# Replicated rows for a recommendation tower: sixteen DRAM blocks per chunk, and xrep in four transfers to 128 partitions

**Profiler page.** How to read it: one execution, slowest core, us unless ns; L and a number is a source line. 1 busy time by engine, 2 the same in 40 slices (tenths; PEclk the granted TensorE clock), 3 DMA queues, 4 the chain that set the end, 5 groups by cost and what they waited for, 6 DMA issues and landing times.

```text
span 521.7 us, 4539 instructions
## 1 busy us (share of the span) xinstructions
PE 487.6 (93%) x1476; PEld 278.4 (53%) x1476; DVE 407.0 (78%) x378; ACT 242.6 (46%) x304; POOL 387.2 (74%) x246
## 2 busy tenths in 40 slices
PE   0277899999999999999999999999999999999998
PEld 0034465555555565655555565656555555555452
DVE  1245899979897998989797989889897979796700
ACT  2233545545455456554454555465544545553402
POOL 6715888979788878889797888888897878555610
PEclk9989999999999999999999999999999999999799
DMA  7697979595969889695959698895959796991000
GB/s 220 168 230 187 225 199 270 157 263 148 245 148 243 194 219 227 188 230 162 222 135 258 158 248 183 209 225 163 235 139 237 181 255 149 238 220 56 1 0 0
DMA packets 28345, 96.96 MB, mean 186 GB/s; under 512 B 6433, under 2 KB 11777, under 8 KB 20130
## 3 DMA queue, kind: packets, MB, share of 16 engines
q1 hardware_dynamic: 24226, 95.63, 73.8%
q0 software_dynamic: 4096, 1.06, 1.8%
HBM read 95.09 MB, written 1.57 MB: 185 GB/s over the span
## 4 chain that ended last, share of the span: by engine, by line
PE 81%; DMA 6%; POOL 5%; DVE 3%; issue 3%; ACT 1%; SPq 0%; DVEq 0%
PE y L478 37%; PE y L468 11%; PE y L457 10%; PE y L455 10%; PE y L441 8%; POOL gathered L282 4%; DMA x_rows<-gathered 2%; DMA gathered<-table,idx 2%; DMA rot<-x_rows 2%; PE h L536 1%; PE z_psum L512 1%; DVE z_whole L347 1%; DVE z_plain L347 1%; PE z_psum L505 1%; PE z_psum L531 1%
## 5 line engine op out<-in xcount | busy, mean ns | idle before, releaser
L298 POOL TENSOR_TENSOR z_low<-z_whole,z_high 128x1024 fp32r<-128x1024 f32 x97 | 228.7, 2387 | 49.1 <-ACT z_high L551 48.9
L478 PE MATMUL y<-z_plain,w_plain 128*128 128x512 f32 x512 | 241.9, 595 | 2.8 <-DVE z_plain L347 2.8
L347 DVE TENSOR_TENSOR z_plain<-xrep,h 128x1024 f32<-128x1024 f32 x128 | 155.3, 1213 | 35.0 <-ACT h L548 32.7
L551 ACT ACTIVATE z_high<-z_whole 128x1024 fp32r<-128x1024 f32 x97 | 102.4, 1055 | 137.8 <-DVE z_whole L347 137.8
L282 POOL DMA_INDIRECT gathered<-table,idx x128 | 131.8, 1029 | 36.9 <-issue 36.6
L478 PEld LDWEIGHTS y<-z_plain,w_plain 128*128 128x128 f32 x512 | 96.8, 189 | 80.1 <-issue 69.9
L455 PE MATMUL y<-z_high,w_high 128*128 128x512 f32 x256 | 126.1, 493 | 1.7 <-ACT z_high L551 1.7
L347 DVE TENSOR_TENSOR z_whole<-xrep,h 128x1024 f32<-128x1024 f32 x97 | 117.5, 1213 | 0.0
L457 PE MATMUL y<-z_high,w_low 128*128 128x512 f32 x256 | 100.8, 394 | 0.0
L468 PE MATMUL y<-z_low,w_high 128*128 128x512 f32 x256 | 96.5, 478 | 0.2 <-POOL z_low L298 0.2
L441 PE MATMUL y<-z_plain,w_sb 128*128 128x512 f32 x128 | 61.8, 625 | 26.4 <-DVE z_plain L340 26.4
(11 more groups left out here) (30 smaller groups left out, 130.9 us busy)
## 6 DMA issues: line engine op xcount, KB each, us to landing
xrep<-x_rows SPq DMA_DIRECT2D x128, 512.0 KB, 14.3
rot<-x_rows SPq DMA_DIRECT2D x32, 512.0 KB, 5.8
rot<-x_rows SPq DMA_DIRECT2D x16, 256.0 KB, 3.1
gathered<-table,idx POOLq DMA_INDIRECT x128, 8.5
rest_rot<-x_rows SPq DMA_DIRECT2D x16, 128.0 KB, 2.2
z_whole<-w SPq DMA_DIRECT2D x2, 512.0 KB, 5.5
w_plain<-w SPq DMA_DIRECT2D x2, 512.0 KB, 6.4
x_rows<-gathered SPq DMA_DIRECT2D x16, 64.0 KB, 1.5
```

The source lines that it names most:

```text
L298: nc.gpsimd.tensor_tensor(out=z_low[:, no % SPLIT_RING, :, :], in0=z_whole[:, whole_no[layer, c, k] % WHOLE_RING, :, :], in1=z_high[:, no ...
L347: return nc.vector.tensor_tensor(out=to, in0=xrep[:, c % 2, UNIT * k:UNIT * (k + 1), :], in1=h[layer - 1][:].unsqueeze(1).to_broadcast([P, ...
L478: last = nc.tensor.matmul(y_of(layer, c)[:], w_plain[layer][:, j, t, :], z_plain[:, no % PLAIN_RING, t, :], start=k + t == 0, stop=False)
L551: return nc.scalar.activation(dst, src, ACT.Copy)
```

**Old kernel.**

| what | before |
|---|---|
| median of 3 runs | 521.91 us |
| profiled execution, its own time | 524.66 us |
| its span in the profile | 521.7 us |
| TensorE busy (PE) | 487.6 us, 93% |
| VectorE busy (DVE) | 407.0 us, 78% |
| ScalarE busy (ACT) | 242.6 us, 46% |
| GpSimd busy (POOL) | 387.2 us, 74% |
| DMA moved | 96.96 MB, mean 186 GB/s |
| the SyncE queue's packets | 73.8% of 16 engines' span |
| VectorE's waits for rot | 27.9 us in 20 waits |
| VectorE's waits for xrep | 2.1 and 1.9 us, once each |

**Computes.**

```python
e = jnp.stack([tbl_0[ids[:, 0]], ..., tbl_31[ids[:, 31]]], axis=1)   # 512 x 32 x 16
x0 = h = e
for i in range(3):
    z = (x0[:, :, None, :] * h[:, None, :, :]).reshape(B, F * G, E)
    y = relu(einsum('oc,bce->boe', Ws[i], z) + bs[i][None, :, None])
    if i != 2:
        x_keep, h = y[:, :64, :], y[:, 64:, :]
    else:
        x_keep = h = y
    xs.append(x_keep)
z = sum(concatenate(xs, axis=1), axis=2)
h = concatenate([z, dense_ctx], axis=1)
h = maximum(h @ W_top1 + b_top1, 0.0)
h = maximum(h @ W_top2 + b_top2, 0.0)
y = h @ W_top3
```

**Change tried.** A chunk's gathered rows are also stored in `x0_blocks`: 16 blocks in DRAM, 8 with fields 0 to 15 and 8 with fields 16 to 31, each of 32 KB. The four transfers of xrep read them, 8 partitions from each block. The blocks are stored right after the rows, ahead of rot in the queue; xrep waits for them, and so does the next use of the gather buffer.

```diff
--- before.py
+++ after.py
@@ -42,6 +42,12 @@
 LAG = 2
 LOW_LAG = 3
 XREP_PARTS = 4
+
+
+
+
+BLOCKS = 16
+COPIES = BLOCKS // 2
 
 
 def kind_of(layer, c, k, chunks):
@@ -62,6 +68,7 @@
     assert chunks >= 4 and batch <= COLS
     assert tiles1 == 2 * PSUM_RING and tiles2 <= 2
 
+    x0_blocks = nc.dram_tensor("x0_blocks", (chunks, BLOCKS, CROSS_TILES * COLS), F32, kind="Internal").ap()
     x0_dram = nc.dram_tensor("x0_rows", (chunks, ROWS, COLS), F32, kind="Internal").ap()
 
 
@@ -172,6 +179,7 @@
         idx_ready = sem("idx_ready")
         rows_gathered = [sem("rows_gathered_a"), sem("rows_gathered_b")]
         x0_stored = [sem("x0_stored_a"), sem("x0_stored_b")]
+        blocks_stored = [sem("blocks_stored_a"), sem("blocks_stored_b")]
         rest_loaded = sem("rest_loaded")
         rot_loaded = [sem(f"rot_loaded{k}") for k in range(UNITS0)]
         xrep_loaded = [[sem(f"xrep_loaded_{'ab'[u]}{q}") for q in range(XREP_PARTS)] for u in range(2)]
@@ -223,6 +231,12 @@
                 rows = x0_dram[c].rearrange("f (s n) -> (f s) n", s=QUARTER)
                 sp.dma_start(rows[0:P, :], gathered[:, u, :]).then_inc(x0_stored[u], 16)
                 sp.dma_start(rows[P:ROWS * QUARTER, :], gathered[0:P // 2, u, :]).then_inc(x0_stored[u], 16)
+                for half in range(2):
+                    piece = gathered[HALF * half:HALF * (half + 1), u, :]
+                    blocks = x0_blocks[c, COPIES * half:COPIES * (half + 1), :]
+                    sp.dma_start(blocks.rearrange("b (r n) -> r b n", r=HALF),
+                                 piece.unsqueeze(1).to_broadcast([HALF, COPIES, LOOKUPS * EMB])
+                                 ).then_inc(blocks_stored[u], 16)
 
             def load_rot(c):
                 sp.wait_ge(x0_stored[c % 2], 32 * (c // 2 + 1))
@@ -244,6 +258,7 @@
 
             def load_xrep(c):
                 u = c % 2
+                sp.wait_ge(blocks_stored[u], 32 * (c // 2 + 1))
                 if c >= 2:
                     sp.wait_ge(plain_made, plains_to[2, c - 2])
                     sp.wait_ge(split_made, splits_to[2, c - 2])
@@ -251,12 +266,11 @@
 
 
                 for q in range(XREP_PARTS):
-                    for half in range(2):
-                        row = CROSS_TILES * half + per * q
-                        win = x0_dram[c][row:row + 1, :]
-                        src = bass.AP(tensor=win.tensor, offset=win.offset, ap=[[0, HALF], [1, per * COLS]])
-                        dst = xrep[HALF * half:HALF * (half + 1), u, per * q:per * (q + 1), :]
-                        sp.dma_start(dst.rearrange("p j n -> p (j n)"), src).then_inc(xrep_loaded[u][q], 16)
+                    win = x0_blocks[c][0:1, per * COLS * q:per * COLS * (q + 1)]
+                    src = bass.AP(tensor=win.tensor, offset=win.offset,
+                                  ap=[[CROSS_TILES * COLS, BLOCKS], [0, P // BLOCKS], [1, per * COLS]])
+                    sp.dma_start(xrep[:, u, per * q:per * (q + 1), :].rearrange("p j n -> p (j n)"),
+                                 src).then_inc(xrep_loaded[u][q], 16)
 
             for c in range(chunks):
                 store_x0(c)
@@ -279,6 +293,7 @@
                 u = c % 2
                 if q == 0 and c >= 2:
                     pool.wait_ge(x0_stored[u], 32 * (c // 2))
+                    pool.wait_ge(blocks_stored[u], 32 * (c // 2))
                 nc.gpsimd.indirect_dma_start(
                     out=gathered[:, u, q * EMB:(q + 1) * EMB], out_offset=None, in_=table,
                     in_offset=bass.IndirectOffsetOnAxis(ap=idx[:, c, q:q + 1], axis=0),
@@ -378,7 +393,7 @@
                 dve.wait_ge(h_ready[layer - 1], 2 * (c + 1))
                 for k in range(UNITS):
                     if layer == 1 and k % (UNITS // XREP_PARTS) == 0:
-                        dve.wait_ge(xrep_loaded[c % 2][k // (UNITS // XREP_PARTS)], 32 * (c // 2 + 1))
+                        dve.wait_ge(xrep_loaded[c % 2][k // (UNITS // XREP_PARTS)], 16 * (c // 2 + 1))
                     make_unit(layer, c, k)
                     if k >= LAG and kind_of(layer, c, k - LAG, chunks) == "D":
                         make_low(layer, c, k - LAG)
```

**Outcome.** The kernel now needs 1.8% more time.

| | before | after |
|---|---|---|
| median | 523.04 us (4 runs) | 533.62 us (4 runs, 528.91 to 534.02) |
| ratio, 95% interval | | 1.0184 (1.0140 to 1.0228) |
| span of the profiled execution | 521.7 us | 531.8 us |
| TensorE busy | 487.6 us | 491.1 us |
| DMA moved | 96.96 MB | 105.37 MB |

What follows compares the result with a forecast made beforehand. Past the start TensorE was taken to bound the kernel, at the start a chain of transfers. 522 us plus 7 us for two block stores at the start, nothing for later chunks, gave 529 us, range 517 to 547.

Steps and rivals of the forecast that it cites:

- The price of a store: One chunk's blocks, 64 pieces of 512 bytes per DMA engine at 37 to 73 ns: 2.3 to 4.7 us, say 3.5.
- The term for the start: Chunk 0's blocks ahead of xrep and chunk 1's ahead of rot lie on the starting chain: 2 x 3.5 = 7 us.
- The term for the steady part: Later chunks: 3.5 us of slack in chunk 7 just absorbs the store; at 4.7 us, 17 us more over 14 chunks.
- No gain from separate blocks: xrep's reads: about the same rate per busy engine, so reading one row many times does not look slow; no gain counted.
- The strongest rival: Separate blocks let xrep's 4 MB be read 7 us faster, chunk 1's store and rot come no later: 521 us; no own chance.

**Why the sum came out near, although two of its terms were wrong.**

**The main cause, shown.** The stores of blocks stand in SyncE's one queue ahead of rot, the load for the products of layer 0. With the same stores issued there but never read the kernel took 530.23 us (ratio 1.0143); with them issued behind rot, 523.95 us (1.0036). So 1.07 points of the 1.84% lie in their place alone. The rest is two small parts: 0.36% that stays with the unread stores behind rot, where they still add load and now delay xrep, the load for layers 1 and 2; and 0.39% for xrep's new way of reading, measured with xrep read in the new form from the table and no store at all. The three add up to 1.82; that they add is an observation, and their intervals are 0.3 to 0.4 points to either side. With one store alone, chunk 0's, and xrep of every chunk reading it, the kernel lost 0.66% (0.21 to 1.10), which fits the 0.39% within the intervals. The Trainium skill, "DMA: Bandwidth & Descriptors", section "Queues, rings and completion order", says that SyncE owns one ring on each DMA engine and that descriptors are consumed in ring order. By that rule rot comes later by what stands ahead of it, and the traces agree: from the row store to the end of VectorE's second layer-0 product it is 14.27 us with the stores ahead of rot and 12.73 with the same stores behind it.

**Direction and range held.** Slower by over 1% was given 0.55, the time 529 us in a range of 517 to 547; it came out at 533.62, ratio 1.0184. That it came so near is luck in part: of 7 us forecast for the start 1.8 came, and of nothing forecast for the chunks behind it 7.4.

**The price of a store lay in its range, below the 3.5 us used.** It was forecast at 2.3 to 4.7 us per chunk from the gather's packets. With the stores unread and ahead of rot the queue's packets took 0.808 x 529.0 = 427 us of 16 engines against 385 before: 42 us over 16 chunks, 2.65 us each, or 41 ns for each of the 64 pieces that one engine moves. With the same stores behind rot it was 0.802 x 522.1 = 419 us: 2.1 us each, or 33 ns.

**What was not foreseen is that half of it is hidden.** The forecast set the whole price against rot. On average the second layer-0 product came only 1.4 us later after the row store (14.15 against 12.74). Rot waits for the row store to land and then needs time to begin: by the packets of the trace its first one starts 3.29 us after the row store's issue in the kernel before, and 4.69 in the kernel after (means over chunks 2 to 15). So of the blocks' 2.65 us some 1.25 are hidden in the time that rot needs in any case. The wait for the landing alone does not hide them: when rest_rot is issued, only about a sixth of their packets have begun. The rest shows on SyncE, where issuing rest_rot and the first rot takes 0.93 and 1.11 us in chunk 7 instead of 0.31 and 0.55.

**The term for the start was wrong.** It put two whole stores, 7 us, on the chain of the first chunks. TensorE's layer 0 of chunk 1 began 1.8 us later (53.72 against 51.93). Chunk 0's blocks delayed its xrep by 1.9 us (issued at 21.32 against 19.40), and with it the store of chunk 1's rows by 1.8; nearly all of chunk 1's own blocks moved while SyncE waited for that row store, and its rot took no longer (7.69 against 7.84 us).

**The term for the steady part was wrong the other way.** The prediction read 3.5 us of slack in chunk 7, from the end of VectorE's second layer-0 product to TensorE's use of it, and let nothing through unless the blocks took 4.7 us. They took 2.65, and the 14 chunks between lost 7.4 us. There were two errors in that slack. First, it compared the product with its own matmul, but VectorE works in order, and a later consumer is tighter: the first split product of layer 2 is ready 4.55 us after the layer-0 product, and TensorE wants that 5.05 us after the chunk's first layer-0 matmul (229.93 - 224.88 in the kernel before). So the product may end about 0.5 us after that matmul starts: 2.2 us of slack in the chunk that was read. Second, that chunk was a good one: there the product ended 1.68 us ahead of the matmul, on average 1.14, and in two chunks it was late by 0.26 and 0.34. After the change it ended 1.13 us late on average, past the 0.5; with unread stores 0.88 late; with the stores behind rot 0.06 late, and from chunk 1's layer 0 to chunk 15's it took 403.04 us (455.89 - 52.85), 0.9 more than before. The two wrong terms, 7 + 0 against 1.8 + 7.4, nearly cancelled.

**A late rot is not made good.** It delays VectorE's products, by them ScalarE's high and GpSimd's low parts, and the gathers of the chunk after next stand behind those low parts on GpSimd; their rows are stored late, and the rot of two chunks on is late in turn. In the kernel after this loop takes 57.98 us from chunk 7 to chunk 9, 0.95 more than TensorE's two chunks before (57.03). TensorE's share of the chain that ended last falls from 81% to 20%; it is 40% with the unread stores ahead of rot and 59% with them behind it. No run shortened another part of the loop, so that it sets the pace is read from the traces alone.

**No gain from separate blocks: as forecast.** The judgment that reading one row many times was not slow rested on equal GB/s per busy engine. Reading xrep from sixteen stretches with no store at all took 398 us of 16 engines instead of 385, and 0.39% more time. The strongest rival, an xrep faster by 7 us, did not occur.

**What stays open.** Why sixteen stretches take 2 to 3% more of the engines was not tried. That the 0.36% left with the stores behind rot comes through later gathers and later xrep is only argued: there the row store was issued 12.67 us ahead of the chunk's first layer-0 matmul instead of 13.88, and VectorE waited 17.0 us for xrep instead of 4.0.

**What to carry to other kernels.**

A transfer that feeds a late consumer is best issued behind the one that feeds the next: the same 8.4 MB of stores, read by nobody, cost 1.4% ahead of rot and 0.4% behind it. But moving it is only safe if nothing waits for it: when xrep had to wait for those stores behind rot, the kernel took 569.71 us. Read slack over several chunks, along everything that the late engine does next and around the loop by which it feeds its own next loads, not against the one instruction that uses the late tile.

**What the runs showed of the hardware that was not expected.**

Stores of 512-byte pieces added 41 ns per piece of a DMA engine ahead of rot and 33 ns behind it; ahead of rot the next load's first packet came 1.40 us later (4.69 against 3.29), about half of the stores' 2.65 us. One 8 KB stretch read by 64 partitions was no slower than sixteen separate stretches read by 8 partitions each: 385 against 398 us of 16 engines for the same bytes.
